# The loop bodies of a two-direction LSTM encoder cut from four pairs of chunks to one

## The diff under test

The constant BODY, the number of pairs in the body of the two encoder loops on TensorE, ScalarE and VectorE, goes from 4 to 1. The first loop makes 28 iterations in place of 7, the second 32 in place of 8. The order of the work in each engine stays the same. The decoder's loop and the loop on GpSimd do not use the constant.

```diff
@@ -36,7 +36,7 @@
 ORDER = (0, 2, 3, 1)
 SX = 256.0
 SW = 256.0
-BODY = 4
+BODY = 1
 LEAD = 6
 LEAST = -1.0e30
```

## The program it belongs to

```python
def step(carry, xw):                      # one LSTM step
    h, c = carry
    z = xw + h @ U
    i, f, g, o = jnp.split(z, 4, axis=-1)
    c = sigmoid(f) * c + sigmoid(i) * tanh(g)
    h = sigmoid(o) * tanh(c)
    return ((h, c), h)

gathered = emb[clip(x[..., None] + offsets, 0, INP_SIZE - 1)]   # 9 rows a token
h = jnp.einsum('btkh,ohk->bto', gathered, W) + b
xn = layernorm(h)
h_fwd = lstm(xn @ Wf + bf, Uf)                     # 512 steps
h_bwd = lstm(xn @ Wb + bb, Ub, reverse=True)       # 512 steps
rep = broadcast(concat([h_fwd, h_bwd]))
h = h + lstm(rep @ Wd + bd, Ud, return_sequences=True) @ Wo + bo   # 512 steps
h = h + ffn(layernorm(h))                          # 6 experts, the best 2 of each token
```

## Baseline

| | us |
|---|---|
| time, median of 3 runs | 1991.64 (1991.38 to 1992.01) |
| profiled execution, span | 1996.6 |
| PE busy | 1610.3 (81%) |
| DVE busy | 1432.6 (72%) |
| ACT busy | 1106.9 (55%) |
| POOL busy | 387.9 (19%) |
| instruction transfers, two queues | 166 packets, 2.72 MB, and 162 packets, 1.33 MB |

### One profiled run, no edit

One profiled execution on the slowest core, in us unless ns is written; L12 is line 12 of the kernel. 1 busy time (PEld: TensorE's weight loads), 2 busy tenths in 40 slices (PEclk: granted clock), 3 DMA queues, 4 the chain that ended last, 5 costly groups with the idle time before them and its releaser, 6 DMA issues.

```text
span 1996.6 us, 77496 instructions
## 1 busy us (share of the span) xinstructions
PE 1610.3 (81%) x25141; PEld 1303.9 (65%) x25141; DVE 1432.6 (72%) x9765; ACT 1106.9 (55%) x8906; POOL 387.9 (19%) x488
## 2 busy tenths in 40 slices
PE   3888888888868777877777688888888888888887
PEld 2766766676756655655656566666666666666665
DVE  5877877787876666666666677777777777777776
ACT  3766766676655555555555455554555555555554
POOL 5433433433340000000000011111111111111111
DMA  3111111111100000000000000000000000000000
GB/s 97 39 34 39 39 34 40 39 33 39 33 3 3 4 4 4 3 4 4 4 4 3 2 3 2 3 3 2 3 2 3 3 2 3 3 2 3 2 3 3
DMA packets 17910, 27.47 MB, mean 14 GB/s; under 512 B 12577, under 2 KB 12581, under 8 KB 17582
## 3 DMA queue, kind: packets, MB, share of 16 engines
q0 software_dynamic: 5120, 18.88, 3.5%
q1 hardware_dynamic: 12462, 4.54, 0.9%
HBM read 21.32 MB, written 2.10 MB: 12 GB/s over the span
## 4 chain that ended last, share of the span: by engine, by line
DVE 36%; PE 27%; ACT 23%; issue 12%; POOL 0%; ACTq 0%; DVEq 0%; POOLq 0%
PE z_igo_f L513 10%; DVE csf L848 9%; ACT tcf L399 8%; DVE hhif L853 6%; PE z_f_f L513 6%; DVE gfcf L842 5%; ACT gff L391 5%; PE pB L513 4%; ACT tcb L399 4%; DVE csb L848 4%; DVE hhib L853 3%; DVE h32b L855 3%; PE z_igo_b L513 2%; DVE gfcb L842 2%; PE pA L691 1%
## 5 line engine op out<-in xcount | busy, mean ns | idle before, releaser
L513 PEld LDWEIGHTS z_igo_f<-hhif,hi 128*128 128x128 f16 x3072 | 223.0, 105 | 332.0 <-DVE hhif L853 266.9
L513 PE MATMUL z_igo_f<-hhif,hi 128*128 128x16 f16 x3072 | 311.8, 182 | 156.5 <-DVE hhif L853 53.3
L399 ACT ACTIVATE tcf<-csf 128x16 f32<-128x16 f32 x1024 | 223.2, 218 | 340.6 <-DVE csf L848 339.4
L391 ACT ACTIVATE gff<-z_f_f 128x16 f32<-128x16 f32 x1024 | 185.6, 181 | 324.0 <-PE z_f_f L513 316.6
L842 DVE TENSOR_TENSOR gfcf<-gff,csf 128x16 f32<-128x16 f32 x1024 | 176.3, 172 | 187.3 <-ACT gff L391 178.8
L853 DVE SCALAR_TENSOR_TENSOR hhif<-gof,tcf 128x16 f16<-128x16 f32 x1024 | 181.1, 177 | 169.7 <-ACT tcf L399 134.9
L513 PE MATMUL z_igo_f<-hhif,lo 128*128 128x16 f16 x3072 | 288.1, 174 | 0.0
L848 DVE TENSOR_TENSOR_SCAN csf<-gif,gfcf 128x32 f32<-128x32 f32 x1024 | 227.1, 222 | 26.5 <-issue 0.3
L853 DVE SCALAR_TENSOR_TENSOR hhib<-gob,tcb 128x16 f16<-128x16 f32 x512 | 161.9, 316 | 115.6 <-ACT tcb L399 111.5
L513 PE MATMUL z_igo_f<-hlof,hi 128*128 128x16 f16 x3072 | 233.4, 174 | 0.0
L513 PEld LDWEIGHTS z_igo_f<-hhif,lo 128*128 128x128 f16 x3072 | 232.1, 109 | 0.0
(11 more groups left out here) (216 smaller groups left out, 6290.8 us busy)
## 6 DMA issues: line engine op xcount, KB each, us to landing
out_h<-yout SPq DMA_DIRECT2D x64, 32.0 KB
rows<-in_table,idx_c POOLq DMA_INDIRECT x62, 3.6
raw<-in_L_attn_Wd SPq DMA_DIRECT2D x2, 256.0 KB, 7.3
raw<-in_L_attn_Uf SPq DMA_DIRECT2D x1, 256.0 KB, 5.3
raw<-in_L_attn_Ub SPq DMA_DIRECT2D x1, 256.0 KB, 5.9
raw<-in_L_attn_Ud SPq DMA_DIRECT2D x1, 256.0 KB, 6.8
raw<-in_L_attn_Wf SPq DMA_DIRECT2D x2, 128.0 KB, 7.6
raw<-in_L_attn_Wb SPq DMA_DIRECT2D x2, 128.0 KB, 7.5
```

The costliest lines, as they stand in the source:

```text
L391: a.activation(gf[d][:], z_f[d][:, k * B:(k + 1) * B], ACT.Sigmoid, scale=1 / S).then_inc(af_, 1)
L399: nc.scalar.activation(tc[d][:], cs[d][:, :, 1], ACT.Tanh).then_inc(at_, 1)
L513: return nc.tensor.matmul(o, l, r, start=start, stop=True, skip_group_check=True)
```

## Expected

The prediction took the encoder's serial recurrence, with a TensorE code-fetch stall at each back edge, as the bound: 21 x 4.2 + 24 x 3.3 = 167 us added to 1992 gives about 2159 us, range 2100 to 2200.

## Measured

Faster: a run takes 1.7% less time than it did.

With bodies of one pair the kernel takes 1958.26 us (1957.23 to 1958.68, 4 runs) against 1991.51 us (4 runs): ratio 0.983 with a 95% interval of 0.9816 to 0.9844, or 33.3 us. The gain is small, 1.7%, but clear of the noise.

A forecast was written before the change was run, and what follows sets the result against it.

The forecast's parts named there:

- The edge of the second loop: Second encoder loop's back edge: 5.07 us against 1.78 us for an ordinary step, so about 3.3 us an edge.
- the cause: At the second loop's back edge: TensorE stands still while code is fetched, in 16 KB pieces, one piece ahead.
- The step that failed: Encoder loops on TensorE: a one-pair body of over two pieces loses its start by its end, adding 167 us.
- the prediction's own rule: Encoder loops on TensorE: the start of a body of over two pieces is given up when its end is reached.
- The stall: Back edges of both encoder loops: TensorE's first matmul stands in "issue", 3.50 us in the second loop.
- The other side: Both encoder loops: three or four pieces stay resident, all 15 stalls vanish, 56 us saved, 1936 us; chance of faster 0.23.
- the 4.2 us that the idle time suggested: First encoder loop's back edge: TensorE waits 4.5 us, some 4.2 us of it on top of an ordinary step.

## Review

### Why the prediction was wrong

**The main cause.** The change took 13 stalls out of the encoder, each of about 3 us, in which all three compute engines fetched the start of their loop's code again. Each stood at a back edge, the jump from the end of a loop's body to its start. In all, with bodies of four pairs the instruction queues carried 166 packets (2.72 MB) for TensorE and 162 (1.33 MB) for the others; with bodies of one pair 17 (0.28 MB) and 17 (0.14 MB), and behind the first iteration of the second loop no transfer at all. The step across a back edge there fell from 5.07 to 2.08 us. The proof that it is the length of each engine's own body: with TensorE's body alone cut to one pair the kernel took 1983.2 us beside 1994.3 us of the kernel before, with ScalarE's and VectorE's alone cut 1998.7 us, with all three cut to two pairs 1950.1 us. Only what frees all three engines gives the gain.

**The edge of the second loop was priced right.** The prediction read 3.3 us an edge there; its seven edges took 23.4 us over the ordinary step. It also read the cause right: code transfers.

**The step that failed: that the start of a body of over two 16 KB pieces has been given up when its end is reached.** The prediction saw TensorE fetch its code in pieces of 16 KB, one piece ahead, and concluded that only the piece in use and the next one are kept, so that a one-pair body would stall at 45 more edges, 167 us. It was not so: no edge of one-pair bodies stalls, and none of two-pair bodies either, with 22 packets on TensorE's queue in the whole kernel. What is fetched ahead need not tell what is kept behind. The rows of before gave only two bounds: the decoder's body, half as long, stayed, and the four-pair body did not. The one-pair body lies between them, and the doubt was settled with 0.75 on the wrong side.

How long the bodies are can be estimated from the trace of before. Between the edges a piece came every 7.4 us in both loops, and a pair takes 14.4 us in the second loop and 16.8 us in the first: 1.9 and 2.3 pieces a pair. The prediction counted two pieces and a little more; by this estimate the one-pair body is over two in the first loop only, so that by the prediction's own rule the second loop, the source of 79 of the 167 us, need not have stalled. The two-pair bodies are 3.9 and 4.6 pieces and stayed; the four-pair bodies are 7.7 and 9.1 pieces and did not. The code of VectorE and ScalarE comes in pieces of 8 KB. With VectorE's body alone long a piece came every 18.0 us in the second loop and every 17.3 us in the first, so that its four pairs are 3.2 and 3.9 pieces; with ScalarE's alone long it was every 21.1 and 19.3 us, or 2.7 and 3.5 pieces. These did not stay, and half of them did.

The Trainium skill (Advanced Engine Details and Errata, ISA Cache) gives TensorE 128 KB and the other engines 32 KB for instructions. In pieces of the sizes seen here that would be, by an estimate, eight for TensorE and four for the others. The runs agree for TensorE, if one piece fetched ahead is counted with the 7.7. For ScalarE the size alone does not settle it: its 2.7 pieces in the second loop, some 22 KB, were fetched anew all the same, and why stays open. The same section of the Trainium skill counts only two lines of 16 KB, and the Trainium skill's page Runtime: NRT & Kernel Launch (Instruction fetch mechanics) lets a branch stall whenever its target lies outside a window of two pages. The run with two pairs, whose TensorE bodies are about four pieces and more and stall at no edge, contradicts that as far as TensorE goes, and the measurement decides. By the size that the Trainium skill gives, the one-pair body would have been forecast to stay.

**The stall was laid to TensorE alone.** In the chain of waits of the kernel before, TensorE's "issue" of 3.50 us hid two more: with only TensorE's body short, the edge still cost 2.96 us in the second loop; with only VectorE's body long 2.8 us, with only ScalarE's 2.35 us. They had lain in parallel, and the chain shows only the last to end. Three long fetches at one edge cost 3.35 us, hardly more than TensorE's alone with 3.17 us.

**The other side had the mechanism right but sizes off.** The prediction gave it 0.23: the one-pair body is kept, every stall vanishes, and the time falls by 56 us. It took 7 edges of 4.2 us in the first loop and 8 of 3.3 us in the second. A loop's last iteration has no edge to come back over, so there were 6 and 7. In the first loop the step at that place takes 3.00 us in any case, because the embedding's work stands in it, and the edge made it some 6.2 us: 3.2 us, not the 4.2 us that the idle time suggested, 19.1 us in all. In the second loop 23.4 us came off, and 8.4 us of short waits inside the long bodies, which had not been counted: each was some 0.2 to 0.5 us at a place fixed in the body. Against this stand 31 new edges of 0.30 us, 9.2 us, in the second loop; in the first loop they cost nothing. These are times of the two traces, which differ by 41.2 us, 7.9 us more than the timed 33.3 us.

**The decoder gave back 4.5 us.** Its loop was not touched, but its chunks of eight steps went from 13.78 to 13.85 us. In the mean only the first of the eight grew, from 1.71 to 1.79 us. In it VectorE's MAX8 starts 0.98 us after the cell update of its step in place of 0.90 us:

```profile
1375.18 0.23 DVE L848 TENSOR_TENSOR_SCAN csf<-gif,gfcf 128x32 f32<-128x32 f32 x1
...
1376.08 0.16 DVE L956 MAX8 p<-pr 128x8 f32<-128x8 f32 x1
```

and after the change

```profile
1330.93 0.23 DVE L848 TENSOR_TENSOR_SCAN csf<-gif,gfcf 128x32 f32<-128x32 f32 x1
...
1331.91 0.17 DVE L956 MAX8 p<-pr 128x8 f32<-128x8 f32 x1
```

It goes with VectorE's one-pair body: three kernels that had it show chunks of 13.85 to 13.87 us, the four with VectorE at two or four pairs 13.77 to 13.78 us, whatever TensorE's and ScalarE's bodies were. That VectorE's decoder code lies at another place in its store, and meets the border of a piece in each round, would explain it; this was not tried and stays open.

**The 2.3 us before the first step are no part of the change.** Every other trace, those with long bodies too, has 45.0 to 45.6 us there, and only the trace of before 47.4 us.

### What to carry to other kernels

A loop body may grow until one of the engines no longer keeps its code, and no further: of one, two and four pairs two were best here (0.978 of the time before, against 0.983 with one). One pair spent some 3 us more on edges and lost 4.5 us in the decoder, and four stalled every engine for about 3 us an edge. Read it from the instruction queues: a body that stays shows next to no packets in its loop, and one that does not pays its fetch at every edge. Check every engine, since stalls of several engines at one edge lie in parallel and cutting some engines' bodies alone gives little or nothing: 11 us gained with TensorE's alone, and 4 us lost with the other two.

### What was not expected of the hardware

- A TensorE body of two pairs, by an estimate 3.9 pieces of 16 KB in the second loop and 4.6 in the first, stayed from one iteration to the next: 22 packets in the whole kernel.
- ScalarE's and VectorE's code comes in packets of 8 KB (1.33 MB in 162), TensorE's in 16 KB (2.72 MB in 166).
- A back edge within kept code costs this chain up to 0.30 us in the second loop, and which engines have it decides: 0.01 us at most with TensorE's body alone short, 0.18 us with ScalarE's short too, 0.30 us wherever VectorE's was at one pair (0.31 us with all three at two). In the first loop, where another wait stands at that place, it costs nothing.
- Inside the long bodies the chain lost 0.2 to 0.5 us at the same four places of every iteration of the second loop. Two of them (0.2 and 0.3 us) came with VectorE's long body, one (0.2 us) with ScalarE's, and the one behind the edge (0.5 us) with TensorE's. A transfer on that engine's instruction queue starts less than 0.9 us from the end of each such step. So the code's passing from one piece to the next is the likely cause; it was not tried by itself.
